# First layer's weight rounding divided between GpSimd and the Vector engine in the PaTH attention stage

## The chip, the cores and the metric

The kernel runs on the 8 cores of one Trainium2 chip. Two cores share a batch element (4 elements, 2 halves); each core computes layer 0 for its whole element and, in layer 1, its half of the rows. No core talks to another. The metric is the device time of the slowest core in microseconds (us); lower is better.

## The reference

Two layers of an adaptive-norm transformer block, in float32. Layer 0 is an attention with 32 heads of 8 channels over 512 tokens, whose logits are corrected by products of Householder-like directions (PaTH attention), then a feed-forward block; layer 1 is softmax attention with 16 heads of 64 channels, then a feed-forward block again. In both feed-forward blocks the activations and the three weights are rounded to a 4-bit grid in blocks of 16:

```
scale = max(max|x| / 6, 1e-12)        # one per block of 16
xn    = x / scale
q     = nearest of {0, .5, 1, 1.5, 2, 3, 4, 6} to |xn|, with xn's sign
x'    = q * scale
h = silu(x' @ w_gate'.T) * (x' @ w_up'.T);  out = h' @ w_down'.T
```

The rounding of layer 0's weights depends on the weights alone, so it can be done at any time after they are loaded and before layer 0's feed-forward block.

## The kernel before

The stages follow each other with a barrier between them: `start` (loads, modulation, projections, convolution), `sweep` (the part of the PaTH recurrence inside chunks of 8 tokens), `path_attention` (between chunks), `project_out0`, `feed_forward` of layer 0, `full_attention`, `feed_forward` of layer 1, `store`.

The change lies in `path_attention`. The 512 tokens are 64 chunks of 8 (`NCH`, `C`), and the 32 heads are two groups of 16 (`NG`), so there are 128 (group, chunk) items, taken in `order`: chunk 0 of both groups, chunk 1 of both, and so on. The two items of one chunk are called a pair here; pair i works on rows of 8(i+1) columns, so that in the trace the width of `path_nmax<-path_s 128x...` tells the pair (128x88 is pair 10). In each pair

- the Tensor engine multiplies the state z with the block-diagonal queries (L731, `path_s`, the scores) and with the block-diagonal directions (L723, `path_z`, the next state), transposes the probabilities of the pair before (L741, `path_t`), and in every fourth pair multiplies four chunks of them with the values (L758, `path_o`);
- the Scalar engine copies the new state (L795) and takes the exponentials (L807, `keep_prob`);
- the Vector engine puts the diagonal block into the scores (L820), takes the row maximum (L822, `path_nmax`), copies the transposed probabilities of the pair before (L676, `keep_probT`), then makes one step of the weight rounding (L866) if one is due, and in every eighth pair picks the heads' own columns (`extract`, L828 and L832);
- GpSimd builds the block-diagonal operands `bdh` and `bdq`, for four chunks at a time (L681, `blocks_of`), double buffered: block k of a group may be written once the scores of the last chunk of block k-2 are done, and is first read in pair 4k. After the last block it computes the output gates (L700 to L704).

Each engine's order is fixed by the loops. What couples them: the scores of an item wait for the exponential of three items before (three banks `ps_s`) and for the copied state; the exponential waits for the maximum; the transposes wait for the exponential; the Vector engine's copies wait for the transposes.

The weight rounding has nine steps for each of three weights: gate and up (88 rows x 512 elements each) and down (128 x 352). `weights_at` gives step n = 9k + step to pair 4 + n, so they sit in pairs 4 to 30. `round_weights` (L123) waits on the semaphore `rounded` for the step before, and `quantise_step` (L87) issues:

- step 0 (L90) block maximum, step 1 (L92) scale, step 2 (L94) reciprocal;
- step 3 (L97) `scalar_tensor_tensor`: x times NUDGE times the reciprocal;
- step 4 (L100) bit mask of the exponent, step 5 (L103) max and multiply;
- steps 6 and 7 (L105, L107) add and subtract, step 8 (L108) times the scale.

Of the kernel before, what the change touches and what calls it, by code (L numbers as in the profile page):

```python
# [16 lines left out]
I32 = mybir.dt.int32  # L17
ALU = mybir.AluOpType
ACT = mybir.ActivationFunctionType
AX_X = mybir.AxisListType.X  # L20

P = 128
# [14 lines left out]
NG = H0 // HG  # L37
# [11 lines left out]
BLK = 16  # L49
FR = 88  # L50
# [10 lines left out]
NUDGE = 1.0 - 2.0 ** -22  # L61
HALF_ULP = 1.5 * 2.0 ** 22
# [14 lines left out]
def last(ap, n):  # L77

    return ap.unsqueeze(2).broadcast_to([ap.shape[0], ap.shape[1], n])
# [7 lines left out]
def quantise_step(dve, k, src, out, amax, scale, inv, xn, grid):  # L87

    if k == 0:
        return dve.tensor_reduce(amax, src, AX_X, ALU.max, apply_absolute_value=True)  # L90
    if k == 1:
        return dve.tensor_scalar(scale, amax, 1.0 / 6.0, 1e-12, ALU.mult, ALU.max)  # L92
    if k == 2:
        return dve.reciprocal(inv, scale)  # L94
    if k == 3:

        return dve.scalar_tensor_tensor(xn, src, NUDGE, last(inv, BLK), ALU.mult, ALU.mult)  # L97
    if k == 4:

        return dve.tensor_scalar(grid.bitcast(I32), xn.bitcast(I32), 0x7F800000, None, ALU.bitwise_and)  # L100
    if k == 5:

        return dve.tensor_scalar(grid, grid, 1.0, HALF_ULP, ALU.max, ALU.mult)  # L103
    if k == 6:
        return dve.tensor_tensor(xn, xn, grid, ALU.add)  # L105
    if k == 7:
        return dve.tensor_tensor(xn, xn, grid, ALU.subtract)  # L107
    return dve.tensor_tensor(out, xn, last(scale, BLK), ALU.mult)  # L108
# [5 lines left out]
def rounding_tiles(m):  # L114

    nb = FT * D // BLK
    return [m.sb(n, [P, nb]) for n in ("amax", "scale", "inv")] + [m.sb(n, [P, nb, BLK]) for n in ("xn", "grid")]


WEIGHT_STEPS = 3 * QUANT_STEPS  # L120


def round_weights(dve, vec, keep, layer, n, tiles, rounded):  # L123

    k = n // QUANT_STEPS
    rows, src = (FR, keep["wg"][:, layer, k, :, :].rearrange("p r d -> p (r d)")) if k < 2 else (P, keep["wd"][:, layer, :])
    blocks = src.shape[1] // BLK
    src = src.rearrange("p (n c) -> p n c", c=BLK)
    if n:
        vec.wait_ge(rounded, n)  # L130
    quantise_step(dve, n % QUANT_STEPS, src, src, *(t[0:rows, 0:blocks] for t in tiles)).then_inc(rounded, 1)


def quantise(dve, step, src, out, amax, scale, inv, xn, grid, ready):
# [327 lines left out]
BCH = 4  # L462
# [144 lines left out]
def path_attention(nc, keep):  # L607
# [6 lines left out]
    with ExitStack() as ctx:  # L614
# [21 lines left out]
        weights_rounded = m.sem("weights_rounded")  # L636
        gate_a, gate_s, gate_steps = m.sb("gate_a", [P, LAYERS, D]), m.sb("gate_s", [P, LAYERS, D]), m.sem("gate_steps")
        rounding = rounding_tiles(m)
# [9 lines left out]
        extract_at = {pos[NG - 1, ob * OCH + OCH - 1] + LT + 2: ob for ob in range(NCH // OCH)}  # L648
        group_end = {r: pos[r, NCH - 1] + LT + 2 for r in range(NG)}
        END = group_end[NG - 1] + 4  # L650
        weights_at = range(NG * BCH, NG * BCH + NG * WEIGHT_STEPS, NG)

        def size(i):
            return C * (i + 1)
# [10 lines left out]
        def scores_through(n):  # L665
            return sum(i >= 1 for _, i in order[:n + 1])
# [12 lines left out]
        def blocks_of(eng, src, dst, k):  # L679

            return eng.tensor_tensor(  # L681
                dst[:].rearrange("p c (h d) -> p c h d", d=HD),
                src[:, :, k * BCH:(k + 1) * BCH].rearrange("p d c -> p c d").unsqueeze(2).broadcast_to([P, BCH, HH8, C]),
                keep["same8"][:].rearrange("p (h d) -> p h d", d=HD).unsqueeze(1).broadcast_to([P, BCH, HH8, HD]), ALU.mult)

        with nc.Block() as block:
            @block.gpsimd
            def _(pool):

                for r, k in bd_blocks[1:]:  # L690
                    if k >= 2:

                        pool.wait_ge(s_done, scores_through(pos[r, (k - 2) * BCH + BCH - 1]))
                    blocks_of(nc.gpsimd, seen[r][:, C:2 * C, :], bdh[r][k % 2], k).then_inc(bd_ready, 1)
                    blocks_of(nc.gpsimd, seen[r][:, 0:C, :], bdq[r][k % 2], k).then_inc(bd_ready, 1)
                step = Steps(pool, gate_steps)
                for k in (2, 5):

                    v = keep["mod"][:, :, k, :]
                    step(nc.gpsimd.tensor_scalar(gate_s[:], v, 0.0, 2.0, ALU.is_ge, ALU.mult))  # L700
                    step(nc.gpsimd.tensor_scalar(gate_s[:], gate_s[:], -1.0, None, ALU.add))
                    step(nc.gpsimd.tensor_tensor(gate_a[:], v, gate_s[:], ALU.mult))
                    step(nc.gpsimd.tensor_scalar(gate_a[:], gate_a[:], 0.25, None, ALU.max))
                    step(nc.gpsimd.tensor_tensor(v, gate_s[:], gate_a[:], ALU.mult))  # L704
# [105 lines left out]
            @block.vector  # L810
            def _(vec):
                def largest(n):

                    r, i = order[n]
                    col = r * NCH + i
                    if i:
                        vec.wait_ge(s_done, scores_through(n))
                    elif n >= 3:
                        vec.wait_ge(exp_done, n - 2)
                    nc.vector.tensor_copy(ps_s[n % 3][:, C * i:size(i)], lg[r][:, C * i:size(i)]).then_inc(own_in, 1)  # L820
                    vec.wait_ge(own_in, n + 1)
                    nc.vector.tensor_reduce(nmax[:, col:col + 1], ps_s[n % 3][:, 0:size(i)], AX_X, ALU.max,  # L822
                                            negate=True).then_inc(max_done, 1)

                def extract(ob):

                    vec.wait_ge(pv_done, v_blocks.index((NG - 1, (ob + 1) * OCH // BCH - 1)) + 1)
                    nc.vector.tensor_tensor(own[:], ps_o[:].rearrange("p (c h i) -> p c h i", h=QH, i=C),  # L828
                                            keep["own4"][:].unsqueeze(1).unsqueeze(3).broadcast_to([P, NG * OCH, QH, C]),
                                            ALU.mult).then_inc(own_read, 1)  # L830
                    vec.wait_ge(own_read, ob + 1)
                    nc.vector.tensor_reduce(oT[:, ob, :, :], own[:].rearrange("p c h i -> p c i h"), AX_X, ALU.add)\  # L832
                        .then_inc(oT_ready, 1)
                    vec.wait_ge(oT_ready, ob + 1)

                def invert_sums(r):

                    cols = slice(r * NCH, (r + 1) * NCH)
                    vec.wait_ge(exp_done, pos[r, NCH - 1] + 1)
                    nc.vector.reciprocal(rinv[:, cols], rsum[:, cols]).then_inc(rinv_ready, 1)  # L840
                    vec.wait_ge(rinv_ready, r + 1)
                    if r:
                        vec.wait_ge(r_done, r)
                    nc.vector.tensor_tensor(rdiag[:], last(rinv[:, cols], C), middle(keep["diag8"][:], NCH), ALU.mult)\
                        .then_inc(rd_ready, 1)

                def divide(r):
                    vec.wait_ge(r_done, r + 1)
                    nc.vector.tensor_tensor(keep["att"][:, r, :].rearrange("p (b c i) -> p b c i", c=OCH, i=C),
                                            oT[:, :, r * OCH:(r + 1) * OCH, :],  # L850
                                            ps_z[r][:].rearrange("p (b c i) -> p b c i", c=OCH, i=C), ALU.mult)\
                        .then_inc(normed, 1)

                blocks_of(nc.vector, seen[0][:, C:2 * C, :], bdh[0][0], 0).then_inc(first_ready, 1)
                blocks_of(nc.vector, seen[0][:, 0:C, :], bdq[0][0], 0).then_inc(first_ready, 1)
                for pair in range(0, END, NG):
                    both = range(pair, min(pair + NG, END))
                    for n in both:
                        if n < S:
                            largest(n)  # L860
                    for n in both:
                        if LT <= n < S + LT:
                            copy_turned(vec, n - LT)
                    for n in both:
                        if n in weights_at:
                            round_weights(nc.vector, vec, keep, 0, weights_at.index(n), rounding, weights_rounded)  # L866
                        if n in extract_at:
                            extract(extract_at[n])
                        for r in range(NG):
                            if n == group_end[r]:  # L870
                                invert_sums(r)
                            if n == group_end[r] + 3:
                                divide(r)
# [543 lines left out]
```

## Time and profile before

| | us |
|---|---|
| median of 3 runs (lowest, highest) | 440.42 (440.27, 442.24) |
| the profiled execution's own time | 441.79 |
| its span on the slowest core (core 5) | 439.2 |
| spans of cores 0 to 7 | 438.9, 434.8, 438.2, 437.4, 438.0, 439.2, 434.6, 437.3 |
| the PaTH attention stage in it | about 113 to 286 |

The profile was taken on the slowest core; the granted clock of TensorE is listed for every core. Busy shares over the whole span: TensorE 80%, Vector engine 80%, Scalar engine 42%, GpSimd 29%. Bracketed times in a timeline row are idle time of that engine before the row and what ended it. "x2" in a timeline row means two instructions merged.

### The profile page before, as it was taken

The page shows a single profiled execution, that of the slowest core. Times are in us where ns is not written, and L with a number is a line of the kernel's source. Part 1 is how long each engine was busy: PE and PEld are TensorE (multiplying, and loading weights), DVE is VectorE, ACT ScalarE, POOL GpSimd, SP SyncE. Part 2 cuts the span into 40 slices and gives each one's busy share as a digit, 9 for nine tenths or more (in the row PEclk, how much of TensorE's full clock was granted, in tenths as well). Part 3 has the DMA queues.
Part 4 walks back from the last instruction along what each step waited for, and adds up shares of the span by engine and source line. Part 5 has one row for each costly group of instructions (what it writes and reads, how often), then busy time and mean ns, then how long its engine had stood idle before and what let it go on. Part 6 is the DMA issues. An engine that isn't in the chain of part 4 may idle for free. (4 is left out here: it accounts for less than half of the span.)

```text
span 439.2 us, 7801 instructions; the slowest of 8 cores (434.6 to 439.2 us)
## 1 busy us (share of the span) xinstructions
PE 352.4 (80%) x2774; PEld 200.0 (46%) x2774; DVE 352.5 (80%) x793; ACT 186.4 (42%) x538; POOL 127.2 (29%) x156
## 2 busy tenths in 40 slices
PE   1766467676698898999999999776768989998765
PEld 0223244344465554555554545453534445555433
DVE  4678799999889979997989878947965777767584
ACT  1284000011556555767686767212103365565121
POOL 7980266661644423333323370010010000000000
PEclk9986699998755858999999999956899999999978
DMA  6910000000000000000000000000000000000000
GB/s 178 305 67 1 1 1 0 0 0 1 1 1 1 3 1 1 2 2 3 1 2 2 1 1 1 2 0 0 0 2 1 0 0 1 0 1 2 1 0 12
DMA packets 3753, 6.67 MB, mean 15 GB/s; under 512 B 1611, under 2 KB 2635, under 8 KB 3499
## 3 DMA queue, kind: packets, MB, share of 16 engines
q1 hardware_dynamic: 3603, 5.92, 4.5%
q8 instruction: 22, 0.36, 0.3%
q0 software_dynamic: 112, 0.26, 0.3%
q14 instruction: 16, 0.13, 0.1%
HBM read 6.05 MB, written 0.13 MB: 14 GB/s over the span
## 5 line engine op out<-in xcount | busy, mean ns | idle before, releaser
L731 PE MATMUL path_s<-keep_z,path_bdq 64*64 64x8 f32 (+62 forms) x504 | 81.3, 437 | 7.0 <-ACT keep_prob L807 6.9
L723 PE MATMUL path_z<-keep_z,path_bdh 64*64 64x8 f32 (+61 forms) x496 | 74.7, 428 | 3.8 <-DVE path_bdq L681 3.8
L807 ACT ACTIVATE keep_prob<-path_s,path_nmax 128x8 f32<-128x8 f32 (+42 forms) x128 | 61.1, 479 | 28.5 <-DVE path_nmax L822 26.9
L676 DVE COPY keep_probT<-path_t 128x128 f32<-128x128 f32 (+3 forms) x128 | 56.6, 482 | 13.9 <-PE path_t L741 13.9
L822 DVE TENSOR_REDUCE path_nmax<-path_s 128x1 f32<-128x8 f32 (+42 forms) x128 | 54.8, 428 | 4.4
L741 PE MATMUL path_t<-keep_ident,keep_prob 128*128 128x128 f32 x320 | 55.5, 308 | 0.7 <-DVE keep_probT L676 0.7
L681 POOL TENSOR_TENSOR path_bdh<-keep_seen,keep_same 128x256 f32<-128x256 f32 x31 | 27.1, 875 | 96.4 <-PE path_s L731 86.6
L795 ACT COPY keep_z<-path_z 128x8 f32<-128x8 f32 (+61 forms) x124 | 43.2, 370 | 27.1 <-PE path_z L723 25.8
L741 PEld LDWEIGHTS path_t<-keep_ident,keep_prob 128*128 128x128 f32 x320 | 36.9, 152 | 25.2 <-ACT keep_prob L807 12.6
L573 PE MATMUL sweep_v<-keep_probT,keep_same 128*128 128x512 f32 (+7 forms) x64 | 28.5, 573 | 22.7 <-DVE keep_probT L506 22.7
L723 PEld LDWEIGHTS path_z<-keep_z,path_bdh 64*64 64x64 f32 x496 | 32.1, 159 | 27.8 <-issue 16.3
L731 PEld LDWEIGHTS path_s<-keep_z,path_bdq 64*64 64x64 f32 x504 | 31.1, 157 | 13.8 <-ACT keep_prob L807 12.8
L1226 ACT ACTIVATE att_prob<-att_s,att_nmax 128x512 f32<-128x512 f32 x32 | 21.7, 683 | 19.8 <-DVE att_nmax L1277 19.8
L556 POOL TENSOR_TENSOR sweep_kprod<-keep_moved,keep_w 128x64 f32<-128x64 f32 (+6 forms) x14 | 18.9, 1348 | 34.1 <-SPq L499 17.3
L543 ACT COPY keep_z<-keep_moved 128x512 f32<-128x512 f32 x4 | 4.1, 1140 | 54.9 <-DVE keep_moved L528 54.9
L681 POOL TENSOR_TENSOR path_bdq<-keep_seen,keep_same 128x256 f32<-128x256 f32 x31 | 26.9, 868 | 0.0
L758 PE MATMUL path_o<-keep_probT,keep_v 128*32 128x128 f32 (+3 forms) x640 | 25.5, 294 | 0.3 <-DVE keep_probT L676 0.3
L573 PEld LDWEIGHTS sweep_v<-keep_probT,keep_same 128*128 128x128 f32 x64 | 11.1, 208 | 30.6 <-DVE keep_probT L506 21.4
L807 ACT ACTIVATION_READ_ACCUMULATOR keep_prob<-path_s,path_nmax 128x1 f32 x128 | 24.9, 195 | 0.0
L1245 POOL COPY att_wide<-att_rinv 128x256 f32<-128x256 f32 x8 | 3.2, 400 | 72.3 <-DVE att_rinv L1281 72.3
L1277 DVE TENSOR_REDUCE att_nmax<-att_s 128x2 f32<-128x1024 f32 x16 | 19.5, 1221 | 4.3 <-PE att_s L1141 4.2
L820 DVE COPY path_s<-keep_lg 128x8 f32<-128x8 f32 x128 | 20.5, 160 | 1.8 <-PE path_s L731 0.5
(229 smaller groups left out, 635.3 us busy)
## 6 DMA issues: line engine op xcount, KB each, us to landing
keep_wqkvT<-in_wqkvT SPq DMA_DIRECT2D x1, 1536.0 KB
keep_wg<-in_wg SPq DMA_DIRECT2D x1, 704.0 KB
start_qkvb<-in_qkvb SPq DMA_DIRECT2D x1, 512.0 KB, 6.4
keep_b_v<-in_b_v SPq DMA_DIRECT2D x1, 512.0 KB
keep_woT<-in_woT SPq DMA_DIRECT2D x1, 512.0 KB
start_wmod<-in_wmod SPq DMA_DIRECT2D x2, 192.0 KB, 6.2
start_wmod<-in_wmod SPq DMA_DIRECT2D x1, 384.0 KB, 7.1
keep_wd<-in_wd SPq DMA_DIRECT2D x1, 352.0 KB
```

Source lines behind the costliest of these rows:

```text
L573: ins = nc.tensor.matmul(ps_v[g][:, lo:c0 + BANK, :].rearrange("p c n -> p (c n)"), keep["same"][:], prod[g][:, lo:c0 + BANK, :].rearrange ...
L676: nc.vector.tensor_copy(probT[r][kb % 2][:, 0:j, i % BCH, :], ps_t[n % 2][:, 0:j * P].rearrange("p (j f) -> p j f", f=P))\
L681: return eng.tensor_tensor(dst[:].rearrange("p c (h d) -> p c h d", d=HD), src[:, :, k * BCH:(k + 1) * BCH].rearrange("p d c -> p c d").un ...
L723: ins = nc.tensor.matmul(ps_z[n % 2][rows, 0:C * i], bdh[r][i // BCH % 2][rows, i % BCH, :], now[rows, :], start=True, stop=True)
L731: ins = nc.tensor.matmul(ps_s[n % 3][rows, 0:C * i], bdq[r][i // BCH % 2][heads, i % BCH, :], now[heads, :], start=True, stop=True)
L741: ins = nc.tensor.transpose(ps_t[n % 2][:, j * P:(j + 1) * P], prob[r][i % BCH][:, j * P:(j + 1) * P], keep["ident"][:])
L758: ins = nc.tensor.matmul(ps_o[q0:q0 + QH * HD, (r * OCH + at) * QH * C:(r * OCH + at + BCH) * QH * C] .rearrange("p (c f) -> p c f", c=BCH ...
L795: nc.scalar.copy(z[r][(i + 1) % 2][:, 0:C * i], ps_z[n % 2][:, 0:C * i]).then_inc(z_copied, 1)
L807: nc.scalar.activation(prob[r][i % BCH][:, 0:size(i)], ps_s[n % 3][:, 0:size(i)], ACT.Exp, bias=nmax[:, col:col + 1], accum_out=rsum[:, co ...
L820: nc.vector.tensor_copy(ps_s[n % 3][:, C * i:size(i)], lg[r][:, C * i:size(i)]).then_inc(own_in, 1)
L822: nc.vector.tensor_reduce(nmax[:, col:col + 1], ps_s[n % 3][:, 0:size(i)], AX_X, ALU.max, negate=True).then_inc(max_done, 1)
L1226: nc.scalar.activation(prob[n % 2][k][:], ps_s[n % 2][:, k, :], ACT.Exp, bias=nmax[:, n, k:k + 1], accum_out=rsum[:, n, k:k + 1]).then_inc ...
```

## The change

The 27 steps on the Vector engine become 30, shared. A separate multiplication of the reciprocal by NUDGE (new step 3) lets the wide multiplication (new step 4) be a plain `tensor_tensor`, which GpSimd takes. Per weight k (0, 1, 2):

- the Vector engine does new steps 0, 1, 2, 3 in pairs 4+12k to 7+12k and new step 5 (the bit mask) in pair 11+12k;
- GpSimd does new step 4 behind the second group's block 3+3k, and new steps 6, 7, 8 and 9 behind the second group's block 4+3k.

All of them still form one chain: each waits on `rounded` for the step before. Step 10, the first of the second weight, is the Vector engine's in pair 16 and waits for GpSimd's step 9; step 20, in pair 28, waits for step 19. Layer 1's weights are rounded as before.

```diff
+SPLIT_STEPS = 10
+
+
+def split_round(eng, keep, n, tiles, rounded):
+
+    k, step = divmod(n, SPLIT_STEPS)
+    rows, src = (FR, keep["wg"][:, 0, k, :, :].rearrange("p r d -> p (r d)")) if k < 2 else (P, keep["wd"][:, 0, :])
+    blocks = src.shape[1] // BLK
+    src = src.rearrange("p (n c) -> p n c", c=BLK)
+    amax, scale, inv, xn, grid = (t[0:rows, 0:blocks] for t in tiles)
+    if n:
+        eng.wait_ge(rounded, n)
+    if step == 0:
+        ins = eng.tensor_reduce(amax, src, AX_X, ALU.max, apply_absolute_value=True)
+    elif step == 1:
+        ins = eng.tensor_scalar(scale, amax, 1.0 / 6.0, 1e-12, ALU.mult, ALU.max)
+    elif step == 2:
+        ins = eng.reciprocal(inv, scale)
+    elif step == 3:
+        ins = eng.tensor_scalar(inv, inv, NUDGE, None, ALU.mult)
+    elif step == 4:
+        ins = eng.tensor_tensor(xn, src, last(inv, BLK), ALU.mult)
+    elif step == 5:
+        ins = eng.tensor_scalar(grid.bitcast(I32), xn.bitcast(I32), 0x7F800000, None, ALU.bitwise_and)
+    elif step == 6:
+        ins = eng.tensor_scalar(grid, grid, 1.0, HALF_ULP, ALU.max, ALU.mult)
+    elif step == 7:
+        ins = eng.tensor_tensor(xn, xn, grid, ALU.add)
+    elif step == 8:
+        ins = eng.tensor_tensor(xn, xn, grid, ALU.subtract)
+    else:
+        ins = eng.tensor_tensor(src, xn, last(scale, BLK), ALU.mult)
+    ins.then_inc(rounded, 1)
@@ path_attention
-        weights_at = range(NG * BCH, NG * BCH + NG * WEIGHT_STEPS, NG)
+        vector_rounds_at = {NG * (BCH + 3 * BCH * k + d): SPLIT_STEPS * k + step
+                            for k in range(3) for d, step in ((0, 0), (1, 1), (2, 2), (3, 3), (7, 5))}
+        pool_rounds_behind = {(NG - 1, 3 + 3 * k + late): range(SPLIT_STEPS * k + first, SPLIT_STEPS * k + end)
+                              for k in range(3) for late, first, end in ((0, 4, 5), (1, 6, 10))}
@@ gpsimd, after the two blocks_of of block (r, k)
+                    for n in pool_rounds_behind.get((r, k), ()):
+                        split_round(nc.gpsimd, keep, n, rounding, weights_rounded)
@@ vector, after the copies of a pair
-                        if n in weights_at:
-                            round_weights(nc.vector, vec, keep, 0, weights_at.index(n), rounding, weights_rounded)
+                        if n in vector_rounds_at:
+                            split_round(nc.vector, keep, vector_rounds_at[n], rounding, weights_rounded)
```

## Rows read from the trace of the kernel before

**Rows 1.** Page, busy time of each engine over the span.

```profile
PE 352.4 (80%) x2774; PEld 200.0 (46%) x2774; DVE 352.5 (80%) x793; ACT 186.4 (42%) x538; POOL 127.2 (29%) x156
```

**Rows 2.** Spans and granted clocks of cores, slowest and fastest.

```profile
core 5: 439.2 us, clock 0.891
core 6: 434.6 us, clock 0.903
```

**Rows 3.** Windows of core 5 (two), core 6 (one): PE, PEld, DVE, ACT, POOL busy, clock.

```profile
113.00:143.00 30.00, 26.07 (x335) 16.66 (x335) 26.70 (x111) 18.40 (x96) 17.23 (x20) 0.54 0.01 2
150.00:164.00 14.00, 14.00 (x136) 8.21 (x136) 11.23 (x38) 7.46 (x33) 3.57 (x5) 0.53 0.01 2
...
150.00:164.00 14.00, 13.12 (x172) 7.50 (x172) 13.23 (x47) 9.21 (x41) 5.09 (x6) 1.00 0.01 2
```

**Rows 4.** Core 6, timeline: first maximum of pairs 10, 18, 26, 34, 42.

```profile
132.43 0.25 DVE L822 TENSOR_REDUCE path_nmax<-path_s 128x1 f32<-128x88 f32 x1
149.19 0.32 DVE L822 TENSOR_REDUCE path_nmax<-path_s 128x1 f32<-128x152 f32 x1
168.45 0.38 DVE L822 TENSOR_REDUCE path_nmax<-path_s 128x1 f32<-128x216 f32 x1
187.10 0.45 DVE L822 TENSOR_REDUCE path_nmax<-path_s 128x1 f32<-128x280 f32 x1
208.37 0.52 DVE L822 TENSOR_REDUCE path_nmax<-path_s 128x1 f32<-128x344 f32 x1
```

**Rows 5.** Core 6, timeline: copies of the transposed probabilities, two and three tiles.

```profile
177.49 0.74 DVE L676 COPY keep_probT<-path_t 128x256 f32<-128x256 f32 x2
188.02 1.01 DVE L676 COPY keep_probT<-path_t 128x384 f32<-128x384 f32 x2
```

**Rows 6.** Core 5, PE timeline: transposes of two neighbouring pairs at half clock.

```profile
138.38 0.69 PE L741 MATMUL path_t<-keep_ident,keep_prob 128*128 128x128 f32 x2
139.95 0.69 PE L741 MATMUL path_t<-keep_ident,keep_prob 128*128 128x128 f32 x2
```

**Rows 7.** Core 5, instructions touching `path_xn`, then L103's; least/median/most ns.

```profile
113.00:290.00 177.00, 10.60 (x15) 0.86 0.01 2
L100 DVE TENSOR_SCALAR path_grid<-path_xn x3: 331/412/791, 127.7 to 172.6; 88x512 int32<-88x512 int32 x2, 128x352 int32<-128x352 int32 x1
L103 DVE TENSOR_SCALAR path_grid<-path_grid x3: 334/412/413, 129.9 to 174.5; 88x512 f32<-88x512 f32 x2, 128x352 f32<-128x352 f32 x1
L92 DVE TENSOR_SCALAR path_scale<-path_amax x3: 167/169/706, 122.9 to 163.9; 88x32 f32<-88x32 f32 x2, 128x22 f32<-128x22 f32 x1
```

**Rows 8.** GpSimd's elementwise instructions by line and shape.

```profile
L288 POOL TENSOR_TENSOR start_angle<-start_rn,start_angle 128x512 f32<-128x512 f32 x2 | 2.5, 1268 | 0.2
L289 POOL TENSOR_SCALAR start_angle<-start_angle 128x512 f32<-128x512 f32 x1 | 1.9, 1947 | 0.1
L563 POOL TENSOR_TENSOR keep_probT<-keep_seen,keep_k 128x512 f32<-128x512 f32 x2 | 3.2, 1584 | 4.9 <-DVE keep_seen L524 4.9
L556 POOL TENSOR_TENSOR sweep_kprod<-keep_moved,keep_w 128x448 f32<-128x448 f32 x2 | 4.0, 1984 | 3.0 <-DVE keep_moved L528 3.0
```

**Rows 9.** Core 5, timeline: pairs 8, 11 and 16 on DVE and POOL.

```profile
126.09 1.29 POOL L681 TENSOR_TENSOR path_bdh<-keep_seen,keep_same 128x256 f32<-128x256 f32 x1
...
134.53 0.84 POOL L681 TENSOR_TENSOR path_bdq<-keep_seen,keep_same 128x256 f32<-128x256 f32 x1
141.39 0.85 POOL L681 TENSOR_TENSOR path_bdh<-keep_seen,keep_same 128x256 f32<-128x256 f32 x1 [6.01 <-PE path_s L731]
...
126.61 0.15 DVE L820 COPY path_s<-keep_lg 128x8 f32<-128x8 f32 x1
...
134.91 1.01 DVE L107 TENSOR_TENSOR path_xn<-path_xn,path_grid 88x512 f32<-88x512 f32 x1
...
144.18 1.03 DVE L97 SCALAR_TENSOR_TENSOR path_xn<-keep_wg,path_inv 88x512 f32<-88x512 f32 x1
```

**Rows 10.** Core 5, timeline: first maximum of pair 34.

```profile
190.61 0.45 DVE L822 TENSOR_REDUCE path_nmax<-path_s 128x1 f32<-128x280 f32 x1
```

## The prediction, made before the changed kernel was run

> **What bounds the kernel now.** I read the engines' busy time first [rows 1]: TensorE and the Vector engine (DVE) both 80%, GpSimd 29%. So GpSimd has room, and an edit that takes work off DVE can pay only where DVE, not TensorE, is last. Next the cores [rows 2]: the time is core 5's, 4.6 us over core 6's. The windows [rows 3] say why: both run the stage's first 27 us or so at TensorE's lower level (the granted clock is 0.54 over 113 to 143; 0.50 is 1.2 GHz), but core 5 is at 0.53 again from 150 to 164, while core 6 is at 1.00 (2.4 GHz). So core 6's timeline shows the loop undisturbed, and core 5's what a fallen clock costs.
>
> Within the stage both engines are nearly full: DVE is busy for 26.70 of 30 us and for 13.23 of 14 (core 6), TensorE for 26.07 and 13.12 [rows 3]. Neither bounds alone: each pair takes what the slower needs, and in every eighth pair DVE's extraction holds TensorE back as well.
>
> To price the rounding I compare stretches of eight pairs, each with one extraction and two blocks of value products, by the first maximum of pairs 10, 18, 26, 34 and 42 [rows 4]: 16.76, 19.26, 18.65 and 21.27 us. The last has no rounding step. I scale it down. The maximum is 0.07 shorter per item one stretch earlier (0.52, 0.45, 0.38, 0.32, 0.25 [rows 4]), so 16 x 0.07 = 1.1; the copies are 0.27 shorter per pair with two tiles instead of three [rows 5], in seven of eight pairs, so 1.9. Without rounding, pairs 26 to 34 would take 21.27 - 3.0 = 18.3: the rounding costs 0.4 there, though its steps are busy for 2.5. Pairs 18 to 26 would take 18.3 - 1.1 = 17.2 against 19.26: 2.0. In pairs 4 to 18 the low clock makes TensorE the bound: its transposes of neighbouring pairs start 1.57 us apart with no wait between [rows 6], and DVE cannot make it faster. The same scaling, with one tile instead of two, gives 17.2 - 1.1 - 1.8 = 14.3 against 16.76 for pairs 10 to 18, so 2.4 at full clock; six of the eight are at half clock, and I take half, 1.2. For pairs 4 to 10 I take 1.0 by the same argument. **Removing all rounding would thus bring about 0.4 + 2.0 + 1.2 + 1.0 = 4.6 us, and at most 5.8.**
>
> **The change, part by part.** *Taken off DVE:* all of L97, L105, L107 and L108, and L103. The fifteen instructions that touch `path_xn` are busy for 10.60 us; less the three masks that stay (0.33 + 0.41 + 0.79 = 1.53), plus L103's 1.16 (0.33 + 2 x 0.41), that is 10.2 us [rows 7]. *Added to DVE:* three multiplications of the small reciprocal, 0.17 each by L92 [rows 7], 0.5; at worst 0.7 each, as one L92 took, 2.1. Net 9.7 of the roughly 15.6 us of rounding (10.2, the masks' 1.5, 1.0 of L92, and 2.8 of L90 and L94, the maximum and the reciprocal), 62%. Were the 4.6 shared in proportion, the gain would be 2.9; were what stays on DVE (maximum, scale, reciprocal, mask, some 5.9 us in fifteen pairs instead of twenty-seven) swallowed wholly by TensorE's pace, 4.6. The steps that go are the long ones, and a long step is what stands out over TensorE's pace, but the last stretch showed that the short ones are nearly free. I take a little above the proportional share: **3.3 us**.
>
> *Added to GpSimd:* per wide weight one multiplication by the broadcast reciprocal and four steps in a row. The plain add and subtract are like L288, 1.27 each; max-and-multiply like L289, 1.95; the multiplication by the broadcast scale I take as L563, 1.58 [rows 8]. The four are 6.1, with some 0.1 between dependent ones 6.4. Low end 4 x 1.27 + 0.3 = 5.4; high end L556's 1.98 for 448 elements, 2.27 for 512, four times and 0.3: 9.4. The down weight is 352/512 of it. GpSimd's total rises by about 2 x 8.1 + 5.6 = 22 us and its own time bounds nothing; what matters is where it stands.
>
> *The waits.* The mask of the first weight comes in pair 11, where DVE's step started at 134.91; GpSimd's block ended at 134.53 + 0.84 = 135.37 [rows 9]. So the four steps start near 135.6 (old clock) and end near 142.0. Two things queue behind them. GpSimd's next block, which before started at 141.39 after 6.01 us of idleness [rows 9], starts some 0.6 late, or 2 to 3 counting that pair 15's scores come earlier; it is first read in pair 20, and pair 18 has its maximum only at 149, so that is hidden, by about 4 us of cover. And DVE's step 10, in pair 16, where its step stood at 144.18 [rows 9]: 9.3 us after pair 11's. Behind a stalled step 10 stand the next pair's maxima, so everything waits. That interval loses at most what DVE sheds in it (0.2, 0.68, 0.67, 0.17 and 0.34 us: 2.1), and with TensorE at half clock more likely 1, so it will be 7.2 to 8.3; the chain, with the mask, needs 0.8 + 6.4 = 7.2. It fits, with at best a microsecond to spare. For the second weight the five pairs from 23 to 28 are 5 x 2.4 = 12 us [rows 4], some 10 after the change: ample. The first wide multiplication falls into GpSimd's hole before block 4 and is needed four pairs later. After the third weight no one waits for the chain before the stage ends near 286: some 90 us of cover. The gates behind the last block do not move.
>
> *Beside a running block*, DVE's wide steps are stretched: L107 took 1.01 at 134.91 beside the block and 0.68 alone, the mask 0.79 against 0.41 [rows 7, 9]. Those wide steps leave DVE. The small copy into the scores bank took 0.15 beside a block at 126.61 [rows 9], the same as alone, so GpSimd's longer steps should not touch it. On this the Trainium skill, "SBUF — State Buffer", section "Who interferes with whom", says that DVE and GpSimd share a port pair as an exclusive lock, that a copy can enter the mode that takes it, and that the second comer stands for the whole instruction. By the strict reading the copies would stand behind the wide steps; the row at 126.61 speaks against it for this copy, which writes PSUM.
>
> **Sum against its own execution.** 441.79 - 3.3 = 438.5. That execution is 1.37 over the median, 440.42; I take the difference off the median: **437.1**. A measurement of this kernel can tell about 0.5%, 2.2 us, from no change.
>
> **The rivals.**
>
> *Absorbed, or paid back in clock (27%).* TensorE's pace takes more of the relief than I think (for: the last rounded stretch gave back 0.4 of 2.5 us), or the granted clock falls again in another place. On core 5 the stretch at 0.53 cost about 3.5 us against core 6 (at pair 34 it stood at 190.61 [rows 10] against 187.10 [rows 4]). One such fall more on the slowest core cancels the gain: 440.4, give or take 2. Against it: core 6 had none [rows 3].
>
> *Core 5's fall disappears (12%).* The relief keeps TensorE steadier and the slowest core loses that stretch. Two other cores stood at 438.9 and 438.2, so they cap it: gain 3.3 + 1 to 3.5, 434 to 436.
>
> *GpSimd's chain stalls DVE (9%, the slower side).* Place: step 10 in pair 16. It begins to cost once the four steps take over 7.5 us; at the high end, 9.4, the stall is 0.8 + 9.4 - 8.3 = 1.9 and half the gain is gone. If a GpSimd step on 88 rows or with a broadcast costs twice the rows, the chain is 13: 5.5 us at pair 16 and 0.8 + 13 - 10.2 = 3.6 at pair 28, less 3.3: +5.8, 446. It becomes slower from a chain of about 11. Against: four shapes of GpSimd rows lie between 1.27 and 1.98 [rows 8].
>
> *The port lock (3%).* If each of the fifteen wide steps held one small copy back for half of itself, 0.7 us, the loss is 10 us less 3.3: 447. The row at 126.61 is against.
>
> *The change does nothing (1%)*: the steps would still be on DVE's path by way of the waits. 440.4.
>
> **How the numbers follow.** The forecast, a gain of 2.2 to 4.7, has 48%. Faster by over 0.5%: 48 + 12 = 60%; within 0.5%: 28%; slower: 9 + 3 = 12%. The range goes from 434.0, which takes in most of the lost-fall case, to 441.0, which takes in most of the absorbed case and leaves the slower ones out.
>
> **What would show it.** Right: DVE's busy time down by 9 to 10 us and GpSimd's up by about 22; the step from pair 18 to 26 on an undisturbed core near 17.5 to 18.2, from 10 to 18 near 15.5, from 34 on unchanged; no idle time of DVE ahead of step 10 in pair 16; GpSimd's plain steps at 1.3 and its four steps at 6 to 6.5. Wrong: DVE idle at pair 16 with `path_grid` or `keep_wg` on GpSimd as releaser; small copies of 0.5 us or more; a granted clock of 0.5 past 143 on the slowest core.

## The result, and the profile after

The changed kernel takes 436.91 us at the median, against 440.99 for the kernel before; the ratio is 0.9878 (95% interval 0.9851 to 0.9905), 5.4 us less, between 4.2 and 6.6. The profiled execution took 436.33, with a span of 434.6 us on core 7. In some executions of either kernel (2 of these 5 of the changed one, none of these 5 of the one before but 8 of 13 on another chip) some cores keep a low clock, in layer 1's attention where a trace shows it; the ratios leave those executions out, and below the stage is compared by its own stretches, which lie ahead of that.

First the page's busy times [rows 1]:

```profile
PE 352.5 (81%) x2774; PEld 199.8 (46%) x2774; DVE 344.2 (79%) x781; ACT 186.4 (43%) x538; POOL 145.0 (33%) x171
```

DVE is busy for 8.3 us less, GpSimd for 17.8 more; TensorE's time is as before. The first maximum of pairs 10, 18, 26, 34 and 42, on core 7 after (the reduction is L862 now), answers to [rows 4]:

```profile
132.25 0.25 DVE L862 TENSOR_REDUCE path_nmax<-path_s 128x1 f32<-128x88 f32 x1
...
147.54 0.32 DVE L862 TENSOR_REDUCE path_nmax<-path_s 128x1 f32<-128x152 f32 x1
...
166.21 0.38 DVE L862 TENSOR_REDUCE path_nmax<-path_s 128x1 f32<-128x216 f32 x1
...
183.89 0.45 DVE L862 TENSOR_REDUCE path_nmax<-path_s 128x1 f32<-128x280 f32 x1
...
205.43 0.52 DVE L862 TENSOR_REDUCE path_nmax<-path_s 128x1 f32<-128x344 f32 x1
```

The stretches are 15.29, 18.67, 17.68 and 21.54 us, where core 6 had 16.76, 19.26, 18.65 and 21.27. The last is longer: a mask now stands in pair 35. Such stretches are the measure in all that follows. They are worked out the same way on every core, as the difference of the start of the first `path_nmax` of two pairs; the table has the median of the eight cores. The whole times of e1_none, e2_fillonly, e3_chain2 and e5_downdve, 441.2, 453.3, 447.5 and 448.1 us at the median, have no ratio and are not used.

| us | pairs 4 to 10 | 10 to 18 | 18 to 26 | 26 to 34 | 34 to 42 | 4 to 42, mean of cores |
|---|---|---|---|---|---|---|
| before | 12.30 | 16.73 | 19.63 | 18.65 | 21.27 | 88.96 |
| after | 11.45 | 14.84 | 18.75 | 17.69 | 21.53 | 84.17 |
| e9_after (the same kernel) | 11.45 | 14.84 | 18.64 | 17.68 | 21.52 | 84.12 |
| e1_none | 11.07 | 15.05 | 16.44 | 17.09 | 21.27 | 80.53 |
| e2_fillonly | 12.30 | 16.98 | 20.34 | 19.42 | 21.27 | 90.38 |
| e3_chain2 | 11.45 | 15.98 | 18.35 | 17.69 | 21.52 | 85.20 |
| e4_chain5 | 11.45 | 19.99 | 19.19 | 19.40 | 21.51 | 91.69 |
| e5_downdve | 11.45 | 14.39 | 18.82 | 17.93 | 22.14 | 84.85 |
| e6_mask5 | 11.78 | 15.29 | 18.08 | 17.93 | 21.26 | 84.20 |
| e7_apart | 12.23 | 15.27 | 17.99 | 18.04 | 21.26 | 85.48 |
| e8_mask755 | 11.45 | 14.85 | 17.96 | 17.93 | 21.27 | 83.44 |

Where stretches differ by more than 0.1 us from core to core, the granted clock differs too, in how long or when it is low. Windows of cores 2 and 7 after (columns: busy time of PE, PEld, DVE, ACT, POOL, then PEclk, DMA share, GB/s) show the largest case:

```profile
132.00:137.00 5.00, 4.38 (x57) 2.77 (x57) 4.29 (x22) 4.23 (x21) 4.99 (x5) 0.52 0.01 3
137.00:141.00 4.00, 4.00 (x68) 2.56 (x66) 3.42 (x18) 3.27 (x17) 3.76 (x5) 1.00 0.00 0
...
132.00:137.00 5.00, 4.12 (x54) 2.63 (x56) 4.44 (x24) 3.85 (x19) 4.98 (x5) 0.50 0.01 3
137.00:141.00 4.00, 4.00 (x50) 2.37 (x42) 2.38 (x12) 2.41 (x13) 3.76 (x4) 0.50 0.00 0
```

On core 2 the clock is back at 2.4 GHz at 137; on core 7 it stays at 1.2 GHz through this window and beyond. On four of the eight cores it came back at 137 to 138 (the early clock below), on the others at 140 to 144 (the late clock); pairs 10 to 18 take 14.25 to 14.40 us with the early clock and 15.28 to 15.49 with the late one. In the kernel before no core showed the early clock (16.72 to 16.85 on all). The long fall that core 5 had from 150 to 164 [rows 3] is gone; but every core now has one short fall of 3.4 us between 147 and 154.4. Core 7 after, then core 6 before:

```profile
150.00:153.00 3.00, 3.00 (x28) 1.80 (x24) 2.53 (x11) 2.05 (x11) 1.71 (x2) 0.50 0.01 3
```

```profile
150.00:153.00 3.00, 2.84 (x32) 1.72 (x34) 2.93 (x11) 2.10 (x11) 1.80 (x2) 1.00 0.02 5
```

In the kernel before five cores had a short fall too, and cores 1 and 6 had none: pairs 18 to 26 took 19.3 to 19.9 us with it and 19.25 without, so it costs 0.1 to 0.7. No core of the changed kernel is free of it, and core 6 of the kernel before is.

GpSimd's chain of the first weight on core 7 after, with the blocks around it (timeline; L155 to L165 are the new function's lines):

```profile
128.55 1.05 POOL L155 TENSOR_TENSOR path_xn<-keep_wg,path_inv 88x512 f32<-88x512 f32 x1
...
134.47 1.09 POOL L719 TENSOR_TENSOR path_bdq<-keep_seen,keep_same 128x256 f32<-128x256 f32 x1
135.53 1.92 POOL L159 TENSOR_SCALAR path_grid<-path_grid 88x512 f32<-88x512 f32 x1
137.53 1.26 POOL L161 TENSOR_TENSOR path_xn<-path_xn,path_grid 88x512 f32<-88x512 f32 x1
138.88 1.26 POOL L163 TENSOR_TENSOR path_xn<-path_xn,path_grid 88x512 f32<-88x512 f32 x1
140.21 1.05 POOL L165 TENSOR_TENSOR keep_wg<-path_xn,path_scale 88x512 f32<-88x512 f32 x1
141.23 0.85 POOL L719 TENSOR_TENSOR path_bdh<-keep_seen,keep_same 128x256 f32<-128x256 f32 x1
```

The four steps take from 135.53 to 141.26, 5.7 us. The block queued behind them starts without idle time where before it had stood 6.01 us [rows 9]. And DVE's step 10, in pair 16, has no idle time ahead of it:

```profile
142.97 0.48 DVE L714 COPY keep_probT<-path_t 128x128 f32<-128x128 f32 x2
143.36 0.67 DVE L147 TENSOR_REDUCE path_amax<-keep_wg 88x32 f32<-88x512 f32 x1
```

What is left on DVE is not all cheap. These two rows list the masks and the multiplications by NUDGE on core 7 after (least, median, most ns):

```profile
L157 DVE TENSOR_SCALAR path_grid<-path_xn x3: 334/412/980, 134.4 to 187.8; 88x512 int32<-88x512 int32 x2, 128x352 int32<-128x352 int32 x1
...
L153 DVE TENSOR_SCALAR path_inv<-path_inv x3: 164/475/610, 126.4 to 177.1; 88x32 f32<-88x32 f32 x2, 128x22 f32<-128x22 f32 x1
```

The mask of 0.98 us is the second weight's, in pair 23: it ran beside a block of GpSimd's. So did the longer two of the reciprocal's steps. On cores 2 and 4 the scale step in pair 17 (L149) was stretched as well, to 0.64 and 0.63 us from 0.17.

### The profile page after: what moved, and what is told of

It reads as the page before. It is cut to its first block and busy times, and to the rows that moved or that the text cites. A ratio compares the mean times of both kernels' runs of the same rounds, so it can differ in the third digit from the quotient of the medians.

```text
span 434.6 us, 7804 instructions; the slowest of 8 cores (427.8 to 434.6 us)
## 1 busy us (share of the span) xinstructions
PE 352.5 (81%) x2774; PEld 199.8 (46%) x2774; DVE 344.2 (79%) x781; ACT 186.4 (43%) x538; POOL 145.0 (33%) x171
## 5 line engine op out<-in xcount | busy, mean ns | idle before, releaser
L771 PE MATMUL path_s<-keep_z,path_bdq 64*64 64x8 f32 (+62 forms) x504 | 78.5, 425 | 5.8 <-ACT keep_prob L847 5.6
L763 PE MATMUL path_z<-keep_z,path_bdh 64*64 64x8 f32 (+61 forms) x496 | 72.4, 417 | 3.8 <-DVE path_bdq L719 3.8
L862 DVE TENSOR_REDUCE path_nmax<-path_s 128x1 f32<-128x8 f32 (+42 forms) x128 | 54.9, 429 | 4.4
L781 PE MATMUL path_t<-keep_ident,keep_prob 128*128 128x128 f32 x320 | 53.6, 300 | 0.7 <-DVE keep_probT L714 0.7
L781 PEld LDWEIGHTS path_t<-keep_ident,keep_prob 128*128 128x128 f32 x320 | 35.6, 148 | 24.2 <-ACT keep_prob L847 12.9
L608 PE MATMUL sweep_v<-keep_probT,keep_same 128*128 128x512 f32 (+7 forms) x64 | 30.4, 606 | 19.2 <-DVE keep_probT L541 19.0
L763 PEld LDWEIGHTS path_z<-keep_z,path_bdh 64*64 64x64 f32 x496 | 31.1, 155 | 26.7 <-issue 15.0
L771 PEld LDWEIGHTS path_s<-keep_z,path_bdq 64*64 64x64 f32 x504 | 30.0, 153 | 12.1 <-ACT keep_prob L847 11.0
L591 POOL TENSOR_TENSOR sweep_kprod<-keep_moved,keep_w 128x64 f32<-128x64 f32 (+6 forms) x14 | 18.9, 1348 | 34.8 <-SPq L534 17.8
L798 PE MATMUL path_o<-keep_probT,keep_v 128*32 128x128 f32 (+3 forms) x640 | 24.5, 287 | 0.3 <-DVE keep_probT L714 0.3
```

The source lines that it names most:

```text
L608: ins = nc.tensor.matmul(ps_v[g][:, lo:c0 + BANK, :].rearrange("p c n -> p (c n)"), keep["same"][:], prod[g][:, lo:c0 + BANK, :].rearrange ...
L763: ins = nc.tensor.matmul(ps_z[n % 2][rows, 0:C * i], bdh[r][i // BCH % 2][rows, i % BCH, :], now[rows, :], start=True, stop=True)
L771: ins = nc.tensor.matmul(ps_s[n % 3][rows, 0:C * i], bdq[r][i // BCH % 2][heads, i % BCH, :], now[heads, :], start=True, stop=True)
L781: ins = nc.tensor.transpose(ps_t[n % 2][:, j * P:(j + 1) * P], prob[r][i % BCH][:, j * P:(j + 1) * P], keep["ident"][:])
L798: ins = nc.tensor.matmul(ps_o[q0:q0 + QH * HD, (r * OCH + at) * QH * C:(r * OCH + at + BCH) * QH * C] .rearrange("p (c f) -> p c f", c=BCH ...
```

## The experiments

### What is there to gain at all: e1_none

```diff
-                            for k in range(3) for d, step in ((0, 0), (1, 1), (2, 2), (3, 3), (7, 5))}
+                            for k in range(0) for d, step in ((0, 0), (1, 1), (2, 2), (3, 3), (7, 5))}
-                              for k in range(3) for late, first, end in ((0, 4, 5), (1, 6, 10))}
+                              for k in range(0) for late, first, end in ((0, 4, 5), (1, 6, 10))}
```

> Leaves out the whole rounding of layer 0's weights (the feed-forward of layer 0 then uses unrounded weights), on both engines: the ceiling. By the prediction's estimate, removing everything brings 4.6 us over pairs 4 to 34 (66.96 us before on core 6): 1.0 in pairs 4 to 10, 1.2 in 10 to 18, 2.0 in 18 to 26, 0.4 in 26 to 34. The changed kernel already shows 0.97 in pairs 26 to 34, so that split must be off; if DVE's relief is what counts, this run stands 0.5 to 1.2 us below the changed kernel's 61.7 to 63.5 over pairs 4 to 34, and about 0.6 more in pairs 34 to 42 with nothing of the mask there (21.27). Rival, that TensorE is already the bound everywhere in this stage: no more than 0.2 below the changed kernel.

Pairs 4 to 42 took 80.53 us (mean of the cores), 3.6 less than the changed kernel and 8.4 less than the kernel before. Both the prediction's 4.6 and the 0.5 to 1.2 below the changed kernel were too low; the rival, under 0.2, is out. To leave the early clock out of it: core 6 of before against core 0 of this run, where the clock came back at the same point, is 12.29, 16.75, 19.26, 18.65, 21.27 against 11.07, 15.09, 16.45, 17.09, 21.27. Neither has a fall between 147 and 154. So rounding cost 1.2, 1.7, 2.8 and 1.6, together **7.3 us**, not 4.6, and the change took 3.6 of them on core 7 (88.2 against 84.6), half; the short fall on core 7 hides at most 0.7 more. Two cores of this run showed what the early clock adds: pairs 10 to 18 in 13.6.

Where my scaled estimate went wrong, pairs 26 to 34 show. I had 18.3 without rounding; the run has, on core 4, 180.02 - 162.93 = 17.09:

```profile
162.93 0.38 DVE L862 TENSOR_REDUCE path_nmax<-path_s 128x1 f32<-128x216 f32 x1
...
167.91 0.41 DVE L862 TENSOR_REDUCE path_nmax<-path_s 128x1 f32<-128x240 f32 x1
...
169.30 0.76 DVE L714 COPY keep_probT<-path_t 128x256 f32<-128x256 f32 x2 [0.47 <-PE path_t L781]
...
170.35 0.42 DVE L862 TENSOR_REDUCE path_nmax<-path_s 128x1 f32<-128x248 f32 x1
...
180.02 0.45 DVE L862 TENSOR_REDUCE path_nmax<-path_s 128x1 f32<-128x280 f32 x1
```

Pair 29, with value products, takes 2.44 us here, and DVE waits 0.47 in it; its like one stretch later, pair 37, takes 3.42 in the same run, and pair 33 takes 4.49 against pair 41's 5.27. These two pairs shrink by 1.0 and 0.8 from one stretch to the one before. I had scaled them by DVE's terms alone, 0.4 each. In these pairs DVE waits for TensorE, and TensorE's own work grows with the tiles: the value products (L798) that start in pair 29 take 0.95 us, in pair 37 1.57. That difference, 1.0, is most of the 1.2 by which the estimate failed in this stretch. The estimate for pairs 18 to 26 started from it: 17.2, where the run has 16.4.

### Does GpSimd's longer occupation cost anything: e2_fillonly

In the kernel before:

```diff
+                    if r == NG - 1 and k in (3, 4, 6, 7, 9, 10):
+                        for _ in range(4 if k % 3 == 1 else 1):
+                            fill(nc.gpsimd.tensor_tensor(filler[:], keep["wqkvT"][:, 0, 0:512], keep["wqkvT"][:, 1, 0:512], ALU.add))
```

> The kernel before, with plain 128 x 512 additions into a spare tile put on GpSimd where the change puts its wide steps (1 behind blocks 3, 6, 9, 4 behind blocks 4, 7, 10), and no work moved: the cost side of the change alone. If GpSimd's longer occupation is harmless, pairs 4 to 34 take 66.9 to 67.8 us on undisturbed cores as before, and DVE's small copies stay at 0.15 to 0.17. If DVE's instructions had to stand behind GpSimd's wide ones (port rival), here DVE's own wide rounding steps fall beside them and are stretched by up to 1.3 us each: pairs 4 to 34 longer by 1 to 4 us.

Pairs 10 to 18 are 0.25 longer and 18 to 26 1.0 longer than core 6's 19.26 (20.29 on the least disturbed core); 26 to 34 is 18.65 on three cores, as before, and longer on the others, which had clock falls. So pairs 4 to 34 take 68.2 us on the undisturbed cores, 1.3 more than core 6's 66.96. The small copies stayed at 0.15 to 0.17, so the port rival fails for them, but it holds for rounding steps. The 0.25 matches the scale step (L92) in pair 14, which took 0.43 instead of 0.17 beside a filler, and the 1.0 matches L97 in pair 25, stretched by 0.98. On core 6 of this run (GpSimd's four fillers in one merged row, and a wide step of DVE that began beside the last of them):

```profile
163.45 5.33 POOL L700 TENSOR_TENSOR path_filler<-keep_wqkvT 128x512 f32<-128x512 f32 x4
...
167.67 1.49 DVE L97 SCALAR_TENSOR_TENSOR path_xn<-keep_wd,path_inv 128x352 f32<-128x352 f32 x1
```

L97 on this weight took 0.51 alone. It began at 167.67, the last filler ended at 168.78, it ended at 169.16: it seems to have stood until the filler was done, as the 0.38 us after that is most of its own time. The Trainium skill ("SBUF — State Buffer", "Who interferes with whom") says that a DVE instruction with two SBUF inputs contends with a GpSimd instruction that reads SBUF, and that the lock on the shared port pair is exclusive. This row agrees. The changed kernel escapes it by its order rather than by luck: its wide steps and DVE's rounding steps are links of one chain, so they never run together. What can still collide with GpSimd's blocks are DVE's masks and its small steps, and some did.

### Does the chain have cover: e3_chain2 and e4_chain5

```diff
                         split_round(nc.gpsimd, keep, n, rounding, weights_rounded)
+                        if n in (SPLIT_STEPS - 2, 2 * SPLIT_STEPS - 2):
+                            for _ in range(2):
+                                fill(nc.gpsimd.tensor_tensor(filler[0:FR, :], keep["wqkvT"][0:FR, 0, 0:512], keep["wqkvT"][0:FR, 1, 0:512], ALU.add))
```

That is e3_chain2; e4_chain5 has `range(5)`.

> The changed kernel with 2 more additions of 88 x 512 (1.26 us each) between steps 8 and 9 of the first and second weight, so that GpSimd's chain of four is 8.4 us instead of 5.7. The prediction said that the chain begins to cost at 7.5. Stall theory: DVE idles 0.5 to 1.5 us ahead of step 10 in pair 16 and nothing in pair 28; pairs 4 to 34 are 0.3 to 1.2 longer than 61.7 to 63.5. Rival (the cover is longer than reckoned): no idle time there and the same length.

> The changed kernel with 5 more additions in each of the two chains: 12.4 us each. Stall theory: 4.5 to 5.5 us of DVE idle time ahead of step 10, 1 to 2 ahead of step 20; pairs 4 to 34 longer by 4 to 6 us, so that the whole kernel is level with the kernel before or slower by up to 1.5 us. If TensorE's pace swallows half of a DVE stall as it swallows half of a relief: only 2.5 to 3.5 longer and still faster than before.

Step 10 on core 0 of e3_chain2 (late clock) and on its core 2 (early clock), then steps 10 and 20 on core 0 of e4_chain5:

```profile
142.07 0.68 DVE L147 TENSOR_REDUCE path_amax<-keep_wg 88x32 f32<-88x512 f32 x1 [0.45 <-POOL keep_wg L165]
```

```profile
143.91 0.68 DVE L147 TENSOR_REDUCE path_amax<-keep_wg 88x32 f32<-88x512 f32 x1 [1.96 <-POOL keep_wg L165]
```

```profile
147.83 0.68 DVE L147 TENSOR_REDUCE path_amax<-keep_wg 88x32 f32<-88x512 f32 x1 [4.45 <-POOL keep_wg L165]
...
180.29 0.52 DVE L147 TENSOR_REDUCE path_amax<-keep_wd 128x22 f32<-128x352 f32 x1 [2.04 <-POOL keep_wg L165]
```

With 8.4 us DVE idles 0.4 in pair 16 on the four cores with the late clock and 1.3 to 2.0 on the four others, where at most 1.5 had been expected; in pair 28 it idles on none. Pairs 10 to 18 then take 15.96 to 16.01 on all cores: the stall takes back what the early clock had given. With 12.4 DVE idles 4.45 (5.97 on the one core with the early clock) and 2.04. Against core 7 of the changed kernel, pairs 4 to 34 are 0.4 us longer on core 0 of e3_chain2 for 0.45 of idle time, and 6.3 longer on the least disturbed cores of e4_chain5 (69.4 against 63.1) for 6.5, a little over the 4 to 6 expected; on four others the clock stayed low for longer, and they are 7.3 to 8.9 longer. So a stall of DVE's is paid nearly in full, where a relief was paid by under half (3.6 for 8.3 of busy time): the rival in the second expectation is out. In all, e4_chain5 is 2.7 us over the kernel before in pairs 4 to 42, and its ratio is 1.0027 (0.9985 to 1.0069).

The chain of 5.7 us thus has about 2 us of cover on cores with the late clock, but 0.6 to 1.2 with the early one (on core 2 of the changed kernel GpSimd's step 9 ends at 140.89 and DVE's step 10 starts at 141.46).

### What the down weight brings: e5_downdve

```diff
-                            for k in range(3) for d, step in ((0, 0), (1, 1), (2, 2), (3, 3), (7, 5))}
+                            for k in range(2) for d, step in ((0, 0), (1, 1), (2, 2), (3, 3), (7, 5))}
+        vector_rounds_at |= {NG * (BCH + 6 * BCH + d): 2 * SPLIT_STEPS + d for d in range(SPLIT_STEPS)}
-                              for k in range(3) for late, first, end in ((0, 4, 5), (1, 6, 10))}
+                              for k in range(2) for late, first, end in ((0, 4, 5), (1, 6, 10))}
```

> The changed kernel with the ten steps of the down weight all on DVE, in pairs 28 to 37; gate and up are shared as changed. If the gain in pairs 26 to 34 comes from the down weight's wide steps that fall there, that stretch goes from 17.68 up by 0.3 to 0.6 and pairs 34 to 42 from 21.53 to about 22.5, since there DVE alone is last and each 0.5 us step counts in full; together 1.2 to 1.6 more than the changed kernel. Rival, that steps in this part are mostly swallowed by TensorE: together under 0.6 more.

Pairs 26 to 34 rose by 0.24 and 34 to 42 by 0.61: 0.85 together, between the two theories. So sharing the down weight is worth that much against ten DVE steps in pairs 28 to 37; the kernel before had its nine in pairs 22 to 30, and no run puts them back there. By this most of the change's gain is in the two wide weights.

### Moving the masks out of GpSimd's way: e6_mask5, e7_apart, e8_mask755

```diff
-                            for k in range(3) for d, step in ((0, 0), (1, 1), (2, 2), (3, 3), (7, 5))}
+                            for k in range(3) for d, step in ((0, 0), (1, 1), (2, 2), (3, 3), (5, 5))}
```

That is e6_mask5; e8_mask755 has `(5 if k else 7, 5)` for the last pair of numbers. e7_apart counts d in items instead of pairs, so that steps 2 and 3 share a pair:

```diff
+        vector_rounds_at = {NG * (BCH + 3 * BCH * k) + d: SPLIT_STEPS * k + step
+                            for k in range(3) for d, step in ((0, 0), (2, 1), (4, 2), (5, 3), (10, 5))}
```

> The changed kernel with the mask (step 5) in pair 9+12k instead of 11+12k, where no GpSimd block runs and where DVE already waits for the transposes behind the value products (1.17 us in pair 21). If the mask's 0.98 beside a block in pair 23 lies on the path: pairs 18 to 26 0.5 to 0.9 shorter than 18.3 to 18.9, pairs 34 to 42 back to 21.27, pair 9 and pair 33 longer by up to 0.4; total 0.5 to 1.0 us less than the changed kernel. Rival, that pair 23 has slack: no change in pairs 18 to 26.

> As e6_mask5, and the multiplication by NUDGE (step 3) follows the reciprocal in pair 6+12k instead of 7+12k, away from the blocks that stretched it to 0.61 and 0.47 us in pairs 7 and 31. Expected 0.3 to 0.6 us less than e6_mask5 in pairs 4 to 34, if a short step beside a block costs its full stretch; if TensorE's pace swallows it, the same as e6_mask5 within 0.1.

> The changed kernel with the mask in pair 11 for the first weight (as changed) and in pairs 21 and 33 for the second and third. From the two runs before it: pairs 4 to 10 as the changed kernel (11.45 against 11.78 with the mask in pair 9), pairs 18 to 26 as e6_mask5 (17.7 to 18.2 against 18.3 to 18.9), pairs 26 to 34 17.93, pairs 34 to 42 21.27. Sum over pairs 4 to 42 0.3 to 0.7 us under the changed kernel and 0.3 under e6_mask5; in the total that is under what the measurement can tell.

The second weight's mask in e6_mask5, on core 6, in pair 21:

```profile
156.05 0.76 DVE L714 COPY keep_probT<-path_t 128x256 f32<-128x256 f32 x2 [1.37 <-PE path_t L781]
156.72 0.41 DVE L157 TENSOR_SCALAR path_grid<-path_xn 88x512 int32<-88x512 int32 x1
```

It takes 0.41 instead of 0.98, and pairs 18 to 26 are 0.6 shorter at the median, as the first theory said. But the first weight's mask in pair 9 costs 0.33, and the third's in pair 33 costs 0.24 and saves 0.27. The sum is 84.20, no better than 84.17, though one core alone had the early clock here, against four; the four stretches other than 10 to 18 are together 0.4 us less by their medians, a little under the 0.5 to 1.0 expected. The ratio is 0.9882 (0.9858 to 0.9907), no better than the changed kernel's. e7_apart was slower where 0.3 to 0.6 less had been expected: step 3 right behind step 2, on core 6, met another block (two lines from its timeline):

```profile
123.53 0.34 DVE L151 RECIPROCAL path_inv<-path_scale 88x32 f32<-88x32 f32 x1
123.90 0.74 DVE L153 TENSOR_SCALAR path_inv<-path_inv 88x32 f32<-88x32 f32 x1
```

It took 0.74 us for 32 elements a row (0.61 in pair 7), and two dependent steps now stand in one pair; which of the two costs more was not separated. Pairs 4 to 10 are 0.45 longer than in e6_mask5, and the ratio is 0.9925 (0.9896 to 0.9954). Two of its cores also had clock falls of 10 us.

e8_mask755 keeps each mask where it is cheapest. Its stretches came out as expected, 83.44 in all, 0.7 under the changed kernel, and its ratio is 0.9855 (0.9829 to 0.9880), the lowest of the study. It was measured on another chip than the changed kernel's first five runs and the intervals overlap, so only the 0.7 us of the stretches, with four cores on the early clock in both, speaks for it.

### The changed kernel again: e9_after

> The changed kernel itself, beside e8_mask755 on one chip. The stage's stretches should repeat: 11.45, 14.25 to 15.5, 18.3 to 18.9, 17.68 and 21.53 us from pair 4 by pairs 10, 18, 26, 34 and 42. If the part of the first result beyond the stage's 4 us (the ratio stood for 5.4) was chance in where the clock falls in later, unchanged stages, the ratio to the kernel before comes out nearer 0.991 than 0.988; if it belongs to the change, 0.988 again.

The stretches repeat to 0.1 us, the early clock again on some cores (14.24 to 14.39 on four). Two of its six executions can be compared, 435.60 and 436.21, so no interval comes with them; they stand at about 0.986 of the 442.21 at the median of the kernel before on that chip. That is nearer to 0.988 than to 0.991, so the gain beyond 4 us seems to be there again.

## Why the prediction was right, and where it was not

The median, 436.91, is 0.2 from the forecast of 437.1, but the gain by the ratio, 5.4, is 2.1 over the 3.3 forecast. The closeness of the first is luck: the medians differ by 4.1 where the ratio stands for 5.4, and in the stage two errors cancel. By its steps:

- **The bound.** Neither engine alone, DVE's relief counting only in part: right. Without any rounding the stage is 7.3 us shorter for 15.6 us of rounding steps; the change took 3.6 for 9.3 of them.
- **The ceiling, 4.6 and at most 5.8: wrong.** It is 7.3. The failed step is the scaling of pairs 34 to 42 down to the stretches before by DVE's durations. The pairs with value products hang on TensorE, and in pairs 26 to 34 they are 1.0 and 0.8 us shorter than their like in 34 to 42, not 0.4 each: the rounding cost 1.6 us there, not 0.4.
- **The share, 3.3 of 4.6: wrong the other way.** It was half. What stays on DVE is not nearly free: with everything gone pairs 18 to 26 fell to 16.4, with the change to 18.8 only. Of these 2.3 us the mask in pair 23 is 0.6 (e6_mask5) and the short fall up to 0.7, as e1_none had none; the rest was not taken apart. The prediction's own argument, that short steps are nearly free, rested on the mis-scaled stretch. The two errors cancel to 3.3 against 3.6.
- **Small terms.** NUDGE was 0.5, at worst 2.1; it is 1.25 (0.16, 0.48, 0.61). The mask beside a block was 0.79 at most; it was 0.98. The mask in pair 35, where DVE alone is last, costs 0.26 and was not in the sum. The scale step that had taken 0.71 in the kernel before takes 0.17. The durations of DVE's rounding steps add up to 15.6 us before and 6.3 after, 9.3 less where 9.7 was forecast; the busy time fell by less, 8.3, because neighbouring instructions overlap in the trace.
- **GpSimd.** The plain steps 1.26 (1.27 forecast), the two-operation step 1.92 (1.95), but the multiplication by a broadcast scale 1.05, not 1.58: the chain is 5.7, not 6.4, and the busy time rises by 17.8, not 22.
- **The port.** The copy beside GpSimd's wide steps stayed at 0.15 to 0.17: right. What blocks still stretch are the mask and the small steps left on DVE, for which the forecast had 0.7 us each at worst.
- **The wait at pair 16.** No idle time, as forecast. The threshold of 7.5 us lies between the two that the runs give: about 8 with the late clock and 6.4 to 7.1 with the early one, which the sum did not have, as pairs 11 to 16 then pass sooner. The slower side, from a chain of 11, was a little low: 12.4 was level.
- **The check on pairs 18 to 26**, 17.5 to 18.2: missed, 18.3 to 18.9; but it was meant for an undisturbed core, and every core had the short fall. The check on 10 to 18, near 15.5: 15.28 to 15.49 with the late clock. The check on 34 to 42, unchanged: missed by 0.26. The granted clock of 0.50 at 150 to 153 on the slowest core, core 7, was named as a sign of being wrong, and it came; it cost 0.7 us at most, not the 3.5 of the rival.
- **The clock.** That core 5's long fall disappears was a rival at 12%, and it is gone in both traces of the changed kernel; as the kernel before has one trace, whether the change removed it is not shown. It is part of why the gain is over 3.3: the mean over the cores of pairs 4 to 42 fell by 4.8, of which core 5's fall is 0.4 (3.4 over eight), the early return on four cores 0.5 (1.0 on half of them), and the short falls of other cores before 0.3. The forecast's 3.3 had none of the three. The time is the slowest core's, and the mean is only a guide to it: between the two profiled executions the slowest core lost 7.3 us in pairs 4 to 42 (91.9 on core 5, 84.6 on core 7), and 0.9 were added ahead of them and 1.8 behind.

What stays open: how the 5.4 us of the slowest core divide, as 0.6 of them are not in the stage's mean and would lie in later stages with unchanged code (from pair 42 to the end 228.0 us before, 226.4 after, 227.5 in e9_after, means of the cores); and what sets the early return, which e1_none too has on three cores, and the short fall at 147 to 154, which all cores of the changed kernel have and none of e1_none. I ran nothing that holds the clock's timing fixed.

## What to carry to other kernels

When two engines are both nearly full, the price of some work on one of them cannot be had by scaling a stretch without it by that engine's durations; find the pairs in which the other engine is last and scale those by its work. A kernel that leaves the work out gives the ceiling in one run. Where an engine with room takes over work in a chain with a full one, keep its links one behind the other: that spares the port. What must then be watched is the time from hand-over to return, here 5.7 us in a gap of about 8, which shrinks to 6.4 to 7.1 where the clock is back early; for a stall is paid nearly in full where a relief was paid by under half.

## What the runs showed of the hardware

- A GpSimd multiplication of 88 x 512 elements by a factor broadcast over 16 neighbours took 1.05 us, less than the addition of two full tensors of that size, 1.26. I had expected it slower.
- A DVE step on 88 x 32 elements took 0.16 us alone and up to 0.82 beside a GpSimd instruction (e7_apart, pair 18, core 2); a 128 x 352 step with two SBUF inputs 0.51 alone and 1.49 beside one. The small copy into PSUM stayed at 0.14 to 0.17 in all runs.
- The same program on eight cores got TensorE's 2.4 GHz back at 137 to 138 us on four, after 20 to 24 us at 1.2 GHz, and at 140 to 144 on the others, after 27.3; that is worth 1.0 us of 15.3 in those eight pairs.
